# Attention layer: initial key loads moved behind the projection stage, and guard matmuls redistributed over the steps

## The diff under test

The projection stage no longer loads pair 1 of `KA` and pair 0 of `KB` as their groups are finished. The attention stage loads them at its start instead, in the same loop as the first masks and values: for each of four groups `KB`, `MT`, `V`, `KA` of pair 1. The counts that TensorE waits for follow: `s_KB` is now a semaphore of the attention stage, and the guards of the first pass wait for `KA[1]` group by group. Guards are made in steps 1 to 28 instead of 0 to 29, with three guards in steps 4, 8, 12, 14, 16, 20, 24 and 28 (before: 4, 12, 20, 28) and two in the others.

```diff
@@ -899,7 +899,7 @@
             return ctx.enter_context(nc.semaphore("c_" + name))
 
         KA, QA, QL, KB, MR, dblk, brow, gm, junk = (T[name] for name in ("KA", "QA", "QL", "KB", "MR", "dblk", "brow", "gm", "junk"))
-        s_KA, s_KB, s_Q, s_MR, s_dblk, s_mk, s_fill = (T[name] for name in ("s_KA", "s_KB", "s_Q", "s_MR", "s_dblk", "s_mk", "s_fill"))
+        s_KA, s_Q, s_MR, s_dblk, s_mk, s_fill = (T[name] for name in ("s_KA", "s_Q", "s_MR", "s_dblk", "s_mk", "s_fill"))
         MC = N // QB
         PER_CHUNK = 2 * SUB
         FIRST_GUARDS = {0: (0, 1), 1: (2, 3), 4: (4, 5), 5: (6, 7)}
@@ -976,20 +976,6 @@
                     sp.dma_start(KA[0:D, 0, x, cols], DR["kh"][x * D:(x + 1) * D, cols]).then_inc(s_KA[0][c // 2], 16)
                     sp.dma_start(KA[D:P, 0, x, cols], DR["kl"][x * D:(x + 1) * D, cols]).then_inc(s_KA[0][c // 2], 16)
 
-            def load_next_keys(c):
-
-                sp.wait_ge(s_qout[1], 32 * (2 * c + 3))
-                if c % 2:
-                    sp.wait_ge(s_KA[1][c // 2], 64)
-                    sp.wait_ge(s_KB[c // 2], 32)
-                cols = slice(c * QB, (c + 1) * QB)
-                for x in range(2):
-                    sp.dma_start(KB[0:D, x, cols], DR["kh"][x * D:(x + 1) * D, cols]).then_inc(s_KB[c // 2], 16)
-                for x in range(2):
-                    row = (2 + x) * D
-                    sp.dma_start(KA[0:D, 1, x, cols], DR["kh"][row:row + D, cols]).then_inc(s_KA[1][c // 2], 16)
-                    sp.dma_start(KA[D:P, 1, x, cols], DR["kl"][row:row + D, cols]).then_inc(s_KA[1][c // 2], 16)
-
             load_first_rows()
             for i in range(RING):
                 sp.sem_inc(s_qout[i], 32)
@@ -1010,7 +996,6 @@
                                  vt[:, s, :, :].rearrange("p (h a) k -> p h (a k)", a=2)).then_inc(s_vout, 16)
                 if g == 0:
                     load_first_queries(1)
-                load_next_keys(g)
             for i in range(RING):
                 sp.wait_ge(s_qout[i], 32 * (NB * PAIRS // RING + 1))
             sp.wait_ge(s_vout, 16 * SUB * (NB + 1))
@@ -1287,7 +1272,7 @@
     GUARDS = 2 * SUB * MC
     M1_USES = HP + SUB
     MASK_OPS = 2 + SUB
-    FIRST_G, LAST_G = 0, 29
+    FIRST_G, LAST_G, EXTRA_G = 1, 28, 14
     CROW_STEP = 30
     HIGH_STEP, LOW_STEP = NT - 2, NT - 1
     MT_LATE = 10
@@ -1304,7 +1289,7 @@
     def guard_count(mb):
         if not FIRST_G <= mb <= LAST_G:
             return 0
-        return 3 if mb in (4, 12, 20, 28) else 2
+        return 3 if mb % 4 == 0 or mb == EXTRA_G else 2
 
     def guards_of(mb):
         first = sum(guard_count(k) for k in range(mb))
@@ -1327,9 +1312,9 @@
 
         return sum(masked_by_vector(k) for k in range(t + 1))
 
-    def keys_landed(count):
-
-        return 64 * (count + 2)
+    def keys_landed(par, count):
+
+        return 64 * (count + (2 if par == 0 else 1))
 
     def by_pool(t):
         return t % F_RING in POOL_SLOTS
@@ -1375,6 +1360,7 @@
 
         s_set = sem("constants_set")
         s_oNh = sem("normalised_high")
+        s_KB = [sem(f"kb_in{i}") for i in range(GROUPS)]
         s_V = [sem(f"v_in{i}") for i in range(GROUPS)]
         s_MT = [sem(f"mask_in{i}") for i in range(GROUPS)]
         s_S = sem("scores")
@@ -1441,8 +1427,10 @@
         def _(sp):
             sp.dma_start(idh[:, :], DR["idh"]).then_inc(s_fill, 16)
             for i in range(GROUPS):
+                load_kb(sp, 0, i)
                 load_mt(sp, 0, i)
                 load_v(sp, 0, i)
+                load_ka(sp, 1, 1, i)
             sp.dma_start(xr[:, :, :], DR["Wo"].rearrange("(c p) n -> p c n", p=P)).then_inc(s_x, 16)
 
             def store(nb):
@@ -1500,11 +1488,11 @@
 
             for par in range(2):
                 for i in range(GROUPS):
-                    sp.wait_ge(s_KA[par][i], keys_landed(2 * NB))
+                    sp.wait_ge(s_KA[par][i], keys_landed(par, 2 * NB))
             for hp in range(HP):
                 sp.wait_ge(s_Q[hp], 96 * (NB + (1 if hp < 2 else 0)))
             for i in range(GROUPS):
-                sp.wait_ge(s_KB[i], 32 * (HP * NB + 2))
+                sp.wait_ge(s_KB[i], 32 * (HP * NB + 1))
                 sp.wait_ge(s_V[i], 16 * (HP * NB + (1 if i < GROUPS - 1 else 0)))
                 sp.wait_ge(s_MT[i], 16 * (NB + (1 if i < GROUPS - 1 else 0)))
             for s in range(SUB):
@@ -1729,7 +1717,7 @@
                 if gi == 0:
                     pe.wait_ge(s_Q[nxt], blk * 96 + 96)
                 if s == 0 and x == 0 and c % (MC // GROUPS) == 0:
-                    pe.wait_ge(s_KA[par][c // (MC // GROUPS)], keys_landed(count))
+                    pe.wait_ge(s_KA[par][c // (MC // GROUPS)], keys_landed(par, count))
                 if gi >= 2 or not isinstance(it, int):
 
                     pe.wait_ge(s_gm, it * GUARDS + (gi - 1))
@@ -1824,11 +1812,11 @@
                             count = nb * 2 + hp // 2
                             pe.wait_ge(s_Q[hp], nb * 96 + 96)
                             for i in range(GROUPS):
-                                pe.wait_ge(s_KA[hp % 2][i], keys_landed(count))
+                                pe.wait_ge(s_KA[hp % 2][i], keys_landed(hp % 2, count))
 
                             pe.wait_ge(s_crowc, nb * (2 * HP) + (2 * hp + 2))
                         if mb % PER == 0:
-                            pe.wait_ge(s_KB[mb // PER], nb * (32 * HP) + 32 * (hp + 2))
+                            pe.wait_ge(s_KB[mb // PER], nb * (32 * HP) + 32 * (hp + 1))
                             if hp == 0:
                                 pe.wait_ge(s_MT[mb // PER], nb * 16 + 16)
                         guards = list(guards_of(mb))
@@ -1891,7 +1879,6 @@
                                 ("gm", [P, 2, SUB, N // QB], F32), ("junk", [P, 2, QB], BF16)):
             T[name] = sb("d_" + name, shape, dt)
         T["s_KA"] = [[ctx.enter_context(nc.semaphore(f"d_ka_in{par}{i}")) for i in range(4)] for par in range(2)]
-        T["s_KB"] = [ctx.enter_context(nc.semaphore(f"d_kb_in{i}")) for i in range(4)]
         T["s_Q"] = [ctx.enter_context(nc.semaphore(f"d_q_in{i}")) for i in range(HP)]
         T["s_MR"] = [ctx.enter_context(nc.semaphore(f"d_mask_rows_in{s}")) for s in range(SUB)]
         T["s_dblk"] = ctx.enter_context(nc.semaphore("d_adj_diagonal_in"))
```

## What the kernel has to compute

```python
h = jnp.maximum(_layernorm(x, axis=-1), 0.0)
# _L1_gnn_ref(h, adj, Wks, Wqs, Wvs, Wo):
adj = jnp.maximum(adjacency_matrix, jnp.eye(n))
keys = jnp.einsum('nj,hjk->hnk', node_matrix, Wks)
queries = jnp.einsum('nj,hjk->hnk', node_matrix, Wqs)
values = jnp.einsum('nj,hjk->hnk', node_matrix, Wvs)
atts = jnp.einsum('hqk,hmk->hqm', queries, keys) / key_dim ** 0.5
atts = atts - 1e+16 * (1.0 - adj)[None, :, :]
atts = jax.nn.softmax(atts, axis=-1)
out = jnp.einsum('hqm,hmk,hko->qo', atts, values, Wo)
x = x + out
```

## Where the time went without the edit

| | before |
|---|---|
| median time (lowest to highest) | 4436.06 us (4434.66 to 4436.65) |
| the profiled execution's own time | 4436.65 us |
| its span in the profile | 4434.7 us |
| TensorE (PE) busy | 4288.5 us, 97% |
| GpSimd (POOL) busy | 3433.3 us, 77% |
| VectorE (DVE) busy | 3649.9 us, 82% |
| ScalarE (ACT) busy | 3254.4 us, 73% |
| share of PE in the chain that ended last | 48% |
| attention's loads per issue: `d_MT`, `d_V` | 1024.0 KB, 520.0 KB |

### One profiled run, no edit

One profiled execution on the slowest core, in us unless ns is written; L12 is line 12 of the kernel. 1 busy time (PEld: TensorE's weight loads), 2 busy tenths in 40 slices (PEclk: granted clock), 3 DMA queues, 4 the chain that ended last, 5 costly groups with the idle time before them and its releaser, 6 DMA issues.

```text
span 4434.7 us, 111259 instructions
## 1 busy us (share of the span) xinstructions
PE 4288.5 (97%) x42445; PEld 2089.0 (47%) x42956; DVE 3649.9 (82%) x7790; ACT 3254.4 (73%) x6022; POOL 3433.3 (77%) x2955
## 2 busy tenths in 40 slices
PE   8899999999999979999999999999999999999998
PEld 4322222222222224455656656666566566566565
DVE  5799999999999855578888878888788788888886
ACT  5566666666666633368888888888888888888886
POOL 2567677676777740069989989989899899899897
PEclk9999999999999989999999999999999999999999
DMA  5567777677676545443433433433334334334333
GB/s 166 168 192 227 218 225 208 204 227 222 205 217 202 161 157 152 131 143 102 132 89 109 124 97 110 126 87 114 118 92 123 105 100 129 100 109 124 100 108 107
DMA packets 466134, 646.07 MB, mean 146 GB/s; under 512 B 50176, under 2 KB 276864, under 8 KB 455488
## 3 DMA queue, kind: packets, MB, share of 16 engines
q1 hardware_dynamic: 387168, 522.36, 38.6%
q10 hardware_dynamic: 73856, 100.83, 8.4%
q0 software_dynamic: 4576, 15.73, 1.1%
HBM read 528.38 MB, written 110.38 MB: 144 GB/s over the span
## 4 chain that ended last, share of the span: by engine, by line
PE 48%; DVE 4%; issue 2%; POOL 1%; ACT 1%; DMA 0%; DVEq 0%; POOLq 0%; SPq 0%; ACTq 0%
PE d_gd L1736 11%; PE d_sc L1752 9%; PE d_sc L1753 9%; PE d_acc L1773 5%; PE d_acc L1775 5%; PE d_acc L1783 5%; PE d_sc L1755 3%; PE d_misc L1801 2%; DVE d_junk L1606 2%; POOL d_PL L1516 1%; DVE d_sc L1695 1%; ACT d_PH L1566 1%; ACT d_PF L1562 0%; PE d_misc L1792 0%; DVE d_gm L1606 0%
## 5 line engine op out<-in xcount | busy, mean ns | idle before, releaser
L1516 POOL TENSOR_TENSOR d_PL<-d_PF,d_PH 128x512 f16<-128x512 f32 x2048 | 2323.5, 1171 | 167.9 <-ACT d_PH L1566 161.6
L1606 DVE CUSTOM_DVE_ANT_0 d_junk<-d_gd,d_MR 128x512 bf16<-128x512 f32 x2048 | 1398.2, 687 | 423.9 <-PE d_gd L1736 422.8
L1562 ACT ACTIVATE d_PF<-d_sc 128x512 f32<-128x512 f32 x2048 | 1244.1, 607 | 372.6 <-DVE d_sc L1695 286.5
L821 DVE SCALAR_TENSOR_TENSOR b_P<-R,u,b_A 128x512 f32<-128x512 f32 x1792 | 1197.1, 738 | 87.0 <-ACT b_A L674 44.4
L1566 ACT ACTIVATE d_PH<-d_sc 128x512 f16<-128x512 f32 x2048 | 1251.0, 611 | 0.0
L867 PE MATMUL b_acc<-b_P,V 128*64 128x512 f32 x4096 | 944.9, 602 | 23.9 <-ACT b_oT L742 12.5
L1736 PE MATMUL d_gd<-d_KA,d_QA 128*128 128x512 f16 x2048 | 778.3, 380 | 35.9 <-DVE d_gm L1606 8.0
L1752 PE MATMUL d_sc<-d_QA,d_KA 128*128 128x512 f16 x2048 | 776.6, 379 | 7.6 <-DMA d_MT<-scratch_mt 3.5
L1753 PE MATMUL d_sc<-d_QL,d_KB 128*128 128x512 f16 x2048 | 776.6, 379 | 0.0
L1773 PE MATMUL d_acc<-d_V,d_PH 128*128 128x65 f16 x8192 | 638.9, 192 | 2.5 <-ACT d_oC L1542 1.7
L1775 PE MATMUL d_acc<-d_V,d_PH 128*128 128x64 f16 x8192 | 639.9, 193 | 0.0
(11 more groups left out here) (140 smaller groups left out, 4110.9 us busy)
## 6 DMA issues: line engine op xcount, KB each, us to landing
d_V<-scratch_v SPq DMA_DIRECT2D x131, 520.0 KB, 4.4
stage<-in_adjT SPq DMA_DIRECT2D x128, 512.0 KB, 5.9
b_srow<-in_adj ACTq DMA_DIRECT2D x256, 256.0 KB, 4.1
b_rows<-in_adj SPq DMA_DIRECT2D x112, 512.0 KB, 5.2
d_MR<-scratch_mr SPq DMA_DIRECT2D x36, 1024.0 KB, 6.7
d_MT<-scratch_mt SPq DMA_DIRECT2D x35, 1024.0 KB, 6.4
scratch_mr<-b_mrow ACTq DMA_DIRECT2D x256, 128.0 KB, 2.3
scratch_mt<-b_MB SPq DMA_DIRECT2D x128, 256.0 KB, 6.2
```

Source lines behind the costliest of these rows:

```text
L821: nc.vector.scalar_tensor_tensor(out=PT[:, m % P_STEPS, h, :], in0=R[:, par, h, :], scalar=T["u"][:, m, h:h + 1], in1=A[m % A_RING][:, :], ...
L1516: eng.tensor_tensor(PL[:, t % H_RING, :], PF[:, t % F_RING, :], PH[:, t % H_RING, :], ALU.subtract).then_inc(s_lowp if by_pool(t) else s_l ...
L1562: nc.scalar.activation(PF[:, t % F_RING, :], sc[(nb * TILES + t) % BANKS][:, :], ACT.Exp, scale=EXP_SCALE)
L1606: nc.vector.tensor_tensor_reduce(out=junk[:, gi % 2, :], in0=gd[gi % 2][:, :], in1=MR[:, s, c * QB:(c + 1) * QB], scale=1.0, scalar=-3.0e3 ...
```

## On the chip

Run time went up by 0.54%.

| | before | changed |
|---|---|---|
| median | 4436.06 us | 4458.81 us |
| lowest to highest | 4434.66 to 4436.65 us | 4455.89 to 4463.32 us |
| ratio, 95% interval | | 1.0054 (1.0041 to 1.0066) |
| the profiled execution's own time | 4436.65 us | 4473.09 us |
| its span | 4434.7 us | 4471.2 us |

The account below looks back on a forecast made before the run. TensorE was taken to bound the kernel, ending the projection stage and busiest in attention. 4436 us before, plus 13 for the seam between these stages, plus 0 for the guards, gave 4449 us, range 4438 to 4461 us.

Parts of the forecast that it names:

- Where the loss stands: At attention's start, once: TensorE waits in three portions, about 10 us, for key loads moved out of the projection stage.
- The size of the seam: Between projection and attention: +13 us, once, from about 10 us of key waits and about 2.5 us of half-speed work.
- the landing time of the last piece: In attention's front load queue: KA[1]'s last piece lands near 1945, 25.6 us from about 1918; TensorE previously there at 1934.7.
- The 370 GB/s: Rate assumed for attention's front load queue, from a range of 338 to 378 GB/s, to move 9.47 MB.
- The clock behind the wait: After the key wait the clock returns at 0.50, so work runs at half speed some 5 us: about 2.5 us more.
- The guards: Re-placed guards over 32 passes: about -5 and +5 us, together zero, give or take 7.
- The price of crowded steps: Waits for guard maxima come mostly at or behind crowded steps, now more numerous: about +5 us over 32 passes.
- the gain at the max row: Guards finishing a step earlier free the max row from weight-load waits: about -5 us over 32 passes.
- The other side: Cheaper seam (some 5 us), guards giving back 0.4 us per pass (13 us): 4428 us; chance of over 0.2% faster 0.07.

## Review

### Why the prediction was right, and which term was half its size

**The main cause.** The kernel is 23 us slower because TensorE, in the first pass of attention (from the max row that it makes ahead of the pass to the next max row), waits 17.0 us for keys that used to be loaded during the projection stage and now stand in one queue with 6.3 MB of masks and values. With these waits the first pass has 10.9 us more of work at half clock, which costs about 5.4 us, and 1.4 us more of wait for the first masks: 23.8 us in all. With the loads moved alone the kernel took 4477.73 us against 4454.63 us (ratio 1.0055); with the guards moved alone 4453.94 us (ratio 1.0000); with the loads moved but the key pieces put ahead of the later masks and values, the wait fell to 0.7 us and the time to 4458.99 us (ratio 1.0006); all three are against the kernel before on their chip, 4454.63 us. So it is neither the guards nor the bytes as such, but what stands ahead of the piece that is wanted at step 4.

**Where the loss stands: right.** The prediction put it at the seam between the stages, once, with a wait in portions, because the projection stage did not wait for these loads and attention's start has only a few microseconds of work ahead of each piece. The trace after shows a first pass of 99.0 us instead of 75.2 us, four waits of 0.65, 7.82, 4.51 and 4.03 us (three portions were predicted), and -0.3 us in sum over everything behind that pass.

**The size of the seam: too small.** It was predicted as 13 us and measured as 23.8 us. The step that failed is the landing time of the last piece: 9.47 MB at 370 GB/s were to take 25.6 us, and it landed 38.2 us behind the first key load's issue (1931.09 to 1969.25 us), which is 248 GB/s with the start of the queue in it. The 370 GB/s were read from a stretch in which the queue held masks, values and `Wo`, and not one of the loads that moved. The kernel before had a row for those: from 1944 to 1948 us, with its key loads in the queue, it moved 187 GB/s while the DMA engines were 0.68 busy. At full share that would be 275 GB/s, an estimate.

```profile
1944.00:1948.00 4.00, 4.00 (x61) 2.59 (x60) 3.33 (x11) 3.65 (x8) 4.00 (x4) 1.00 0.68 187
```

That row alone would not have given the right size. With 275 GB/s for the 3.15 MB of keys and 370 GB/s for the 6.32 MB of masks and values, the transfers take 28.5 us, and with 2 to 3 us from issue to landing about 31 us: 5 to 6 us more than predicted, where 12 to 13 us were missing. Only the whole mixture at 275 GB/s comes to 37 us, and at attention's start before no stretch has that mixture. In the changed kernel it moved 249 to 305 GB/s from 1944 to 1964 us. Why is not settled. With transfers over 128 partitions instead of 64 the last piece landed after 36.5 us, with all key pieces behind the masks and values after 33.4 us, and in that place with rows of 8 KB instead of 2 KB after 43.1 us. But single executions differ by themselves: with the guards' old placing the same mixture took 39.9 us, and two executions that had issued the same loads moved 331 and 300 GB/s.

**The clock behind the wait: right.** The prediction reckoned the seam from how late the last piece lands, so only work at half speed behind the last wait came on top, and it charged 2.5 us for that. From the matmul at 1969.25 us to 1973.1 us the matmuls are 0.43 us apart, then 0.22 us: 3.9 us at 1.2 GHz, 1.9 us lost. The rest of the 5.4 us that the half clock costs in this pass lies between the waits, where TensorE would have waited for the next piece anyway. The Trainium skill, "TensorE: Matmul & The Clock Gate", section "Wait — 56ns, not 53.3ns?", gives start-to-start 426.7 ns for 512 columns on the cold array and 215.7 ns on the warm one; the trace agrees with 0.43 and 0.22 us.

**The guards: right in sum.** They were put at zero, give or take 7 us, as two effects that cancel. Alone they give a ratio of 1.0000 (0.9991 to 1.0009). In the trace of the changed kernel they cost 1.3 us in the second pass (77.7 to 79.0 us), give back about 0.3 us in each later block of four passes, -1.4 us from the end of the first pass to the last max row, and the stretch behind the last max row is 1.1 us longer. The price of crowded steps is there (weight-load waits for guard maxima 71.7 instead of 60.3 us; at which steps they fall, the rows ahead of the prediction did not show), and so is the gain at the max row (its 16.9 us of waits for `d_cmh` are gone, though 11.4 us stand in their place in which it waited for nothing that the profile shows). The two single sizes, 5 us each way, were not measured apart. With the guards moved alone the first pass is 1.6 us shorter, but nearly all of that is the clock, which is full sooner there (3.1 us of work at half clock instead of 6.2 us).

**The total.** Predicted 4449 us in a range of 4438 to 4461 us; measured 4458.81 us, near the upper edge, by the one term. That it stayed inside owes something to the width of the range: the seam was 10.8 us larger than predicted. The other side, an end at 4428 us through small loads that overtake the large ones, did not occur. In the changed kernel single key transfers did land up to 2.3 us ahead of the values issued just before them, but the last transfer of each piece, for which TensorE waits, landed behind those values.

### What to carry to other kernels

A load that hid under a busy stage cost nothing here, and the same load at the head of the next stage, which wants it within its first steps, cost 23 us: count the bytes queued ahead of the wanted piece, not the bytes of the piece. If it has to stand there, issue it in the order of its first use; here issuing the four key pieces ahead of the later masks and values took the loss from about 23 us to about 4 us, which is within noise of nothing. And do not carry a queue's rate over to a queue with other transfers in it: take it from a row with the same mixture, or leave the range wide.

### What was not expected of the hardware

- The busy share of the DMA engines stays near 1.0 and above while the rate differs widely: 378 GB/s at a share of 1.07 before, 249 GB/s at 1.08 after. A full share does not say that the queue moves bytes at its best rate.
- Transfers of 8 KB rows to 64 partitions were the slowest of all, in the one execution that has them. With them in the queue it moved little more than 200 GB/s at a full share, by the DMA view from 1958 to 1962 us:

```profile
DMA packets 339, 0.82 MB, mean 206 GB/s; under 512 B 15, under 2 KB 15, under 8 KB 313
...
q1 hardware_dynamic: 339, 0.82, 101.8%
```

- Layer 0, whose code is the same in all kernels, started its last transposes 13.9 us later in one profiled execution than in another, and the kernel before took 4436.06, 4454.63 and 4441.40 us in three measurements. A loss or gain of 20 us is only to be seen against the kernel beside it, or from a mark inside the trace.
